# Gates and joins of the next chunk moved under the convolution, and SyncE's order rearranged, in a routed two-layer kernel

## The chip, the cores and the metric

The kernel runs on one core of one Trainium2 chip, in one launch. The metric is the device time of that core in microseconds, as the median over runs. The engines are named PE (TensorE), DVE (VectorE), ACT (ScalarE), POOL (GpSimd) and SP (SyncE); SP and ACT issue ordinary DMAs, each through a queue of its own, and POOL issues the indirect ones.

## The reference, cut to what matters

The input is 16 images of 64 channels and 28 x 28 pixels in float32. Four blocks, each with a residual, are applied in turn:

```python
x = x + _L0_conv_ref(_ln_c(x), ...)   # two binary 3x3 convolutions between three batch norms
t = _to_tokens(x)
t = t + _L0_ffn_ref(_ln_t(t), ...)    # 16 experts, hidden 128, the 2 best of each token
x = _from_tokens(t, x)
x = x + _L1_conv_ref(_ln_c(x), ...)   # sign(x - alpha) convolved with sign(weight), 3x3
t = _to_tokens(x)
t = t + _L1_ffn_ref(_ln_t(t), ...)    # 8 experts, hidden 682, the 2 best of each token
x = _from_tokens(t, x)
```

A token is one pixel with its 64 channels, so there are 12544. Each feed-forward layer takes a softmax over its router's logits, keeps the two best experts of each token, and adds their outputs weighted by two gates. The convolution of the second block works on a whole image, needs the first feed-forward layer's outputs added to it, and is itself followed by the second layer's routing.

## The kernel before, in words

X holds the 16 images in SBUF as 128 partitions (two halves of 64 channels) by 8 images of 784 pixels, 6272 columns. A and B are work buffers of the same shape. The columns are cut in three ways. A group (TGROUPS) is 512 columns, and there are 13 of them. A chunk of the routing (CHUNKS) is 8 or 11 blocks of 128 columns, and there are five. A piece (YPIECES) is what one DMA fetches of a layer's expert outputs: piece 0 is group 0, pieces 1 to 6 hold two groups each (the last one and a quarter).

A feed-forward layer scatters the outputs of each token's two experts to DRAM (y_ffn). When the last scatter has landed, `fetch_outputs` reads them back: SP the outputs of each token's best expert into A, ACT those of the second into B, seven DMAs each, with one semaphore for each piece. `combine` then multiplies A by the first gates (DVE, line 2022) and B by the second ones (POOL, line 672), adds every third group of B onto A on DVE (the join, line 2013; PE then transposes that group once and not twice), transposes the products on PE with a sum in PSUM (line 1099), and adds the result to X on DVE (line 2005).

The second layer's `route` runs over the five chunks. For each one PE, DVE and POOL combine the first layer's groups that complete the chunk's images (`mid_groups(c)`: 4, 3, 1, 3 and 2 groups), then `norm2_conv2(c)` normalizes the chunk's images (2, 2, 1, 2, 1), takes signs, convolves them on PE (18 matmuls to an image, in two banks) and adds the sums to X on DVE (line 1515). Then `token_norm` and `choose` compute the logits, the two experts and the slots of each token. `choose` writes the slot list of the best experts and then that of the second best (line 1711, semaphore slots_found), and after that the gates. POOL dispatches the chunk's rows by these lists, one indirect DMA for 128 tokens and one choice (line 603). PE waits for the second slot list of a chunk before it begins to combine the next.

After the last chunk DVE makes the layer's tables (each expert tile's place, ROT), and the second layer's weights are prepared: SP loads the down weights and the two up weights (lines 459 to 467, 18 DMAs for the latter), fills the padding with zeros, and then waits until PE has transposed the last split up weights (ffn_res_ready, ffn1_split_turned). Only then does it read the places of the first tiles into registers (`find`, line 489), loads the tiles' weights within SBUF (line 509), waits until POOL's dispatches have landed, and loads the token rows (`load_rows`, lines 497 and 500). The experts then run tile by tile on PE (lines 940 and 960).

At the end the second layer's outputs are fetched and combined in the same way, and SP stores X in pairs of images as soon as their groups have been added (line 545). Every engine has a hand-written program of its own, in order, and they meet in semaphores.

Of the kernel before, what the change touches and what calls it, by code (L numbers as in the profile page):

```python
# [13 lines left out]
PIX = H * W  # L14
HALVES = 2
PER = N // HALVES
# [84 lines left out]
def program(nc, x_in, d, out):  # L101
    ctx = ExitStack()
    with ctx:
# [304 lines left out]

        def fetch_outputs(eng, l, k, buf):

            t = l.tag
            for v in range(l.ring):
                eng.wait_ge(sem(f"{t}_scattered{v}"), len(range(v, l.tiles, l.ring)) * l.QS * 16)
            for n, groups in enumerate(YPIECES):
                a, b = groups[0][0], groups[-1][1]
                eng.dma_start(buf[:, a * P:b * P],
                              ybuf[t][k * TOKENS:(k + 1) * TOKENS, :].rearrange("(p n) c -> p (n c)", p=P)[:, a * P:b * P])\
                    .then_inc(sem(f"y_loaded{n}"), 16)
# [3 lines left out]
        def _(sp):  # L422
# [22 lines left out]
            for l in LAYERS:  # L445
# [9 lines left out]
                else:  # L455
# [6 lines left out]
                    for w in range(2):  # L462
                        for e in range(l.E):
                            sp.dma_start(natw()[:, e, w:l.blocks - 1:2, :],  # L464
                                         up_w[t][w][e, 0:l.span, :].rearrange("(k r) c -> r k c", r=l.R))\
                                .then_inc(sem(t + "_up_loaded"), 16)
                        sp.dma_start(natw()[w * l.gap:w * l.gap + l.tail, :, l.blocks - 1, :],
                                     up_w[t][w][:, l.span:l.hidden, :].rearrange("e r c -> r e c"))\
                            .then_inc(sem(t + "_up_loaded"), 16)
# [52 lines left out]

                sp.wait_ge(sem("ffn_res_ready"), nth(l))
                sp.wait_ge(sem(t + "_split_turned"), 2 * l.E * l.K * 2 // 8)
                places = [find(v) for v in range(l.ring)]
# [16 lines left out]
            for j in range(0, PER, 2):  # L542
                sp.wait_ge(sem("ffn1_added"), added((j + 2) * PIX))
                for s in range(HALVES):
                    sp.dma_start(out_v[s, :, j:j + 2, :], X[half(s), j * PIX:(j + 2) * PIX].rearrange("p (j q) -> p j q", j=2))\
                        .then_inc(sem("out_written"), 16)
            sp.wait_ge(sem("out_written"), 16 * PER)
# [576 lines left out]
        def _(act):  # L1124
# [149 lines left out]
            def wide_prep():  # L1274
                l = L1
                t = l.tag
                for e in range(l.E):
                    act.wait_ge(sem(t + "_down_turned"), e + 1)
                    act.activation(W2S(l)[:, e * l.res:(e + 1) * l.res], ps[4 + e % 2][:, 0:l.res], ACT.Copy)\
                        .then_inc(sem(t + "_down_out"), 1)  # L1280
# [147 lines left out]
        def _(dve):  # L1428
# [61 lines left out]
            def norm2_conv2(c):  # L1490
# [31 lines left out]
                for j in images(c):  # L1522
                    sign(j)
                for j in images(c):
                    add(j)
# [196 lines left out]
            def route(l):  # L1722
# [5 lines left out]
                for c, groups in enumerate(CHUNKS):  # L1728
                    if l is L0:
                        block_output(c)  # L1730
                        dve.wait_ge(sem("x1_done"), images(c).stop)
                    else:
                        combine(L0, mid_groups(c))
                        norm2_conv2(c)
                        dve.wait_ge(sem("conv2_bank_free"), 2 * images(c).stop + 2)
# [264 lines left out]
            def combine(l, groups):  # L2000
# [17 lines left out]
                for g in groups:  # L2018
# [8 lines left out]
                    if len(todo) > ADDLAG:  # L2027
                        add(todo.pop(0))
                if joined(groups.stop - 1):
                    join(groups.stop - 1)  # L2030
                for g in todo:
                    add(g)
                dve.wait_ge(sem(t + "_added"), groups.stop)
# [36 lines left out]
```

## Time and profile before

| | |
|---|---|
| median of 3 runs | 1556.18 us (1555.93 to 1557.01) |
| the profiled execution, own time | 1556.54 us |
| its span, first to last instruction | 1554.8 us |
| granted TensorE clock, mean | 0.736 of full speed |
| PE matmuls busy | 945.2 us (61%) |
| DVE busy | 919.9 us (59%) |
| POOL busy | 1059.1 us (68%) |

The profile shows one execution. Times are microseconds from the start of its span. A share of busy time is an average over stages with different limits: layer 0's routing, its experts (about 425 to 727), the second convolution with layer 1's routing (727 to 957), the preparation of layer 1's weights (964 to 1056), its experts (1056 to 1518) and the last combination.

### The profile page before, as it was taken

To read this page: it belongs to the slowest core of one execution; us is meant where nothing else is said; L and a number is where in the kernel's file an instruction comes from. 1 tells how busy PE (TensorE), PEld (TensorE's weight loads), DVE (VectorE), ACT (ScalarE), POOL (GpSimd) and SP (SyncE) were. 2 spreads that over 40 slices of the span, in tenths; PEclk is the share of its full clock that TensorE was granted. 3 is DMA by queue.
4 is the path that set the end of the run, shared out by engine and by line. 5 is a ranking of instruction groups with operands and counts; after the bars stand their busy time and mean duration, and the time that the engine had idled before them with its cause. 6 is when DMAs were issued, how large, how long until landed. Compare 5 with 4: busy or idle time off the path is not lost.

```text
span 1554.8 us, 30861 instructions
## 1 busy us (share of the span) xinstructions
PE 945.2 (61%) x7640; PEld 698.5 (45%) x7641; DVE 919.9 (59%) x1691; ACT 700.3 (45%) x1141; POOL 1059.1 (68%) x1027
## 2 busy tenths in 40 slices
PE   7784344020067767772674542147889889899965
PEld 2342233020044334331353331146778778778855
DVE  4767765640054444442545655436888888888865
ACT  3331222030065555550222221186777787777850
POOL 5000777777667777776275777772888888888884
PEclk9897556555575555555887765558999999999988
DMA  4000000320122222222100002612223223223217
GB/s 92 4 0 0 24 25 26 65 57 28 35 60 67 64 64 63 64 58 103 65 26 21 25 26 49 126 44 51 77 76 83 73 80 82 73 79 79 78 39 249
DMA packets 162849, 93.35 MB, mean 60 GB/s; under 512 B 110414, under 2 KB 144011, under 8 KB 162796
## 3 DMA queue, kind: packets, MB, share of 16 engines
q1 hardware_dynamic: 133980, 59.85, 15.5%
q0 software_dynamic: 26560, 25.97, 5.5%
q10 hardware_dynamic: 2256, 6.87, 1.2%
q8 instruction: 28, 0.46, 0.1%
q14 instruction: 25, 0.20, 0.0%
HBM read 30.06 MB, written 32.34 MB: 40 GB/s over the span
## 4 chain that ended last, share of the span: by engine, by line
PE 37%; POOL 20%; issue 17%; DVE 13%; DMA 5%; ACT 4%; SPq 2%; POOLq 0%; DVEq 0%; ACTq 0%
PE bank L940 14%; POOL rows_ffn L603 13%; PE bank L960 8%; POOL y_ffn L626 7%; PE bank L775 5%; DMA y_ffn<-A,DIS 3%; PE bank L1099 2%; DVE A L346 2%; SPq L464 1%; DMA B<-y_ffn 1%; PE bank L811 1%; ACT WSTK L1300 1%; PE bank L829 1%; PE bank L702 1%; ACT B L1312 1%
## 5 line engine op out<-in xcount | busy, mean ns | idle before, releaser
L603 POOL DMA_INDIRECT rows_ffn<-ROWS,IDX x392 | 399.6, 1019 | 289.4 <-DVE IDX L1711 168.1
L626 POOL DMA_INDIRECT y_ffn<-A,DIS x438 | 476.4, 1088 | 133.6 <-issue 87.6
L940 PE MATMUL bank<-RINS,WSTK 128*128 128x256 f16 x2332 | 286.7, 275 | 26.5 <-DMA IDS<-rows_ffn 15.4
L940 PEld LDWEIGHTS bank<-RINS,WSTK 128*128 x2332 | 222.5, 98 | 58.2 <-issue 29.4
L1312 ACT ACTIVATE B<-bank,SCL 128x1024 f32<-128x1024 f32 x159 | 177.0, 1113 | 88.9 <-PE bank L940 80.2
L960 PE MATMUL bank<-FB,A 128*128 128x128 f16 (+1 forms) x2332 | 157.8, 220 | 33.7 <-DVE A L346 26.7
L1905 DVE SCALAR_TENSOR_TENSOR B<-bank,SCL,B 128x1024 f32<-128x1024 f32 x106 | 136.1, 1284 | 65.2 <-ACT B L1312 37.7
L1318 ACT ACTIVATE A<-B 128x1024 f16<-128x1024 f32 x159 | 166.5, 1047 | 0.7 <-DVE B L1911 0.7
L960 PEld LDWEIGHTS bank<-FB,A 128*128 128x128 f16 (+1 forms) x2332 | 138.7, 98 | 51.4 <-issue 45.8
L346 POOL TENSOR_TENSOR A<-B,A 128x512 f16<-128x512 f32 x106 | 123.8, 1168 | 41.1 <-DVE A L346 38.0
L346 DVE TENSOR_TENSOR A<-B,A 128x512 f16<-128x512 f32 x159 | 141.3, 889 | 3.3
L1026 PE MATMUL bank<-XS,WSTK 128*128 128x256 f16 x452 | 113.0, 401 | 49.2 <-DVE A L1964 45.0
L1015 PE MATMUL bank<-ident,RINS 128*128 128x128 f16 x226 | 41.6, 285 | 122.3 <-DMA RINS<-rows_ffn 89.4
L1964 DVE SCALAR_TENSOR_TENSOR A<-bank,FB,A 128x256 f32<-128x256 f32 x113 | 54.6, 483 | 98.6 <-PE bank L1026 88.8
L1364 ACT ACTIVATE XS<-bank 128x256 f16<-128x256 f16 x113 | 43.3, 383 | 142.3 <-PE bank L1015 141.0
L1015 PEld LDWEIGHTS bank<-ident,RINS 128*128 128x128 f16 x226 | 16.9, 108 | 166.6 <-issue 127.2
L775 PE MATMUL bank<-PAD,CW 128*128 (+1 forms) x432 | 83.1, 357 | 11.9 <-ACT PAD L1185 6.3
L1026 PEld LDWEIGHTS bank<-XS,WSTK 128*128 x452 | 52.1, 116 | 84.9 <-issue 73.1
L1947 DVE TENSOR_SCALAR DIS<-RINS 128x2 uint32<-128x2 int32 x113 | 19.2, 170 | 117.7 <-DMA y_ffn<-A,DIS 117.7
L1099 PE MATMUL bank<-ident,A 128*128 128x128 f32 x196 | 41.2, 328 | 72.9 <-DVE A L2022 30.7
L1042 PE MATMUL bank<-FB,A 128*128 128x128 f16 x452 | 67.7, 301 | 5.1 <-DVE A L1953 5.0
L1099 PEld LDWEIGHTS bank<-ident,A 128*128 128x128 f32 x196 | 34.5, 238 | 75.3 <-issue 71.8
(254 smaller groups left out, 1549.4 us busy)
## 6 DMA issues: line engine op xcount, KB each, us to landing
FB<-RES SPq DMA_DIRECT2D x106, 192.0 KB
RINS<-rows_ffn SPq DMA_DIRECT2D x113, 65.0 KB
y_ffn<-A,DIS POOLq DMA_INDIRECT x438, 2.2
rows_ffn<-ROWS,IDX POOLq DMA_INDIRECT x392, 2.2
A<-y_ffn SPq DMA_DIRECT2D x10, 512.0 KB, 9.8
B<-y_ffn ACTq DMA_DIRECT2D x10, 512.0 KB, 10.4
FB<-RES SPq DMA_DIRECT2D x113, 33.5 KB
X<-in_x SPq DMA_DIRECT2D x8, 392.0 KB, 9.1
```

Of the source, the lines that this page charges most:

```text
L346: return eng.tensor_tensor(dst, HIDW[p][s, cols], high, ALU.subtract)
L603: pool.indirect_dma_start(scr[t], bass.IndirectOffsetOnAxis(ap=IDX[:, k, n:n + 1], axis=0), ROWS[:, n, :], None).then_inc(sem(f"{t}_dispat ...
L626: pool.indirect_dma_start(ybuf[t], bass.IndirectOffsetOnAxis(ap=DI[t][v][:, q:q + 1], axis=0), YG[t][v][:, q, :], None, bounds_check=TOPK ...
L775: m = pe.matmul(ps[bank + u][:, 0:CT], CW[i][:, t, :], PAD[:, bass.ds(j, 1), u * ROWSH + ky:u * ROWSH + ky + ROWSH, kx:kx + W] .rearrange( ...
L940: m = pe.matmul(duo[up_place(v, p, w)][:, h * l.S:(h + 1) * l.S][:, mine], WSTK[:, bass.ds(e[u] * l.stk + (2 * n + part) * P, P)], XSW[v][ ...
L960: m = pe.matmul(ps[6 + v % 2][:, q * P:(q + 1) * P], part[p][0:r, at], w, start=(k == 0 and q == 0 and part is HHW), stop=last, skip_group ...
L1026: m = pe.matmul(ps[1 + 2 * w + parity(u, k)][0:l.sizes[k], 0:l.S], WSTK[:, bass.ds(e * l.stk + ((w * l.K + k) * 2 + part) * l.R, l.sizes[k])],
L1042: m = pe.matmul(ps[5 + u][:, q * P:(q + 1) * P], part[b][0:r, q * P:(q + 1) * P], w, start=(k == 0 and q == 0 and part is HH), stop=(k == ...
L1099: m = pe.matmul(ps[4 + g % 4][:, (i - a) * P:(i - a + 1) * P], buf[:, i * P:(i + 1) * P], ident[:, :], start=(buf is parts[0]), stop=(buf ...
L1312: act.activation(SILW[b], duo[up_place(v, p, 0)], ACT.Silu, scale=SCL[:, 11:12]).then_inc(sem("silu"), 1)
L1318: act.activation(HHW[p], HIDW[p], ACT.Copy).then_inc(sem("hidden_high"), 1)
L1905: dve.scalar_tensor_tensor(HIDW[p], src, SCL[:, 12:13], SILW[b], ALU.mult, ALU.mult)\
```

## The change

Five things are changed.

1. `combine` gets two switches. In the second layer's routing, the gating and the joins of the next chunk's groups stand in DVE's program between the signs and the additions of this chunk's convolution. Ahead of a chunk (other than the first) DVE then only adds.
2. The up weights of layer 1 are loaded by two engines: SP issues the nine DMAs of the first weight, ACT the nine of the second, ahead of its evictions of the transposed down weights.
3. `fetch_outputs` issues pieces 0 and 1, waits until piece 0 has landed on both queues, and then issues the others. This holds for both layers and both queues.
4. SP reads the places of the first tiles ahead of its wait for the weight preparation, and not behind it, in both layers.
5. The result is stored image by image and not in pairs: 16 DMAs of half the size, each as soon as its groups have been added.

```diff
+        def stage_up(eng, w):
+            l = L1
+            for e in range(l.E):
+                eng.dma_start(natw()[:, e, w:l.blocks - 1:2, :],
+                              up_w["ffn1"][w][e, 0:l.span, :].rearrange("(k r) c -> r k c", r=l.R))\
+                    .then_inc(sem("ffn1_up_loaded"), 16)
+            eng.dma_start(natw()[w * l.gap:w * l.gap + l.tail, :, l.blocks - 1, :],
+                          up_w["ffn1"][w][:, l.span:l.hidden, :].rearrange("e r c -> r e c"))\
+                .then_inc(sem("ffn1_up_loaded"), 16)
...
             for n, groups in enumerate(YPIECES):
                 a, b = groups[0][0], groups[-1][1]
+                if n == 2:
+                    eng.wait_ge(sem("y_loaded0"), 32 * nth(l))
                 eng.dma_start(buf[:, a * P:b * P],
...
-                    for w in range(2):
-                        for e in range(l.E):
-                            sp.dma_start(natw()[:, e, w:l.blocks - 1:2, :],
...
+                    stage_up(sp, 0)
...
+                places = [find(v) for v in range(l.ring)]
                 sp.wait_ge(sem("ffn_res_ready"), nth(l))
                 sp.wait_ge(sem(t + "_split_turned"), 2 * l.E * l.K * 2 // 8)
-                places = [find(v) for v in range(l.ring)]
...
-            for j in range(0, PER, 2):
-                sp.wait_ge(sem("ffn1_added"), added((j + 2) * PIX))
+            for j in range(PER):
+                sp.wait_ge(sem("ffn1_added"), added((j + 1) * PIX))
                 for s in range(HALVES):
-                    sp.dma_start(out_v[s, :, j:j + 2, :], X[half(s), j * PIX:(j + 2) * PIX].rearrange("p (j q) -> p j q", j=2))\
-                        .then_inc(sem("out_written"), 16)
-            sp.wait_ge(sem("out_written"), 16 * PER)
+                    sp.dma_start(out_v[s, :, j, :], X[half(s), j * PIX:(j + 1) * PIX]).then_inc(sem("out_written"), 16)
+            sp.wait_ge(sem("out_written"), 16 * HALVES * PER)
...
             def wide_prep():
                 l = L1
                 t = l.tag
+                act.wait_ge(sem("ffn_staging_free"), nth(l))
+                act.wait_ge(sem(t + "_staging_zeroed"), 1)
+                stage_up(act, 1)
                 for e in range(l.E):
...
                 for j in images(c):
                     sign(j)
+                if c + 1 < len(CHUNKS):
+                    combine(L0, mid_groups(c + 1), turned=False)
                 for j in images(c):
                     add(j)
...
-                        combine(L0, mid_groups(c))
+                        combine(L0, mid_groups(c), gate=c == 0)
...
-            def combine(l, groups):
+            def combine(l, groups, gate=True, turned=True):
...
-                for g in groups:
+                for g in groups if gate else ():
                     a, b = TGROUPS[g]
                     if TGROUPS[g] == YPIECES[piece_of(g)][0] or g == groups.start:
                         dve.wait_ge(sem(f"y_loaded{piece_of(g)}"), 32 * nth(l))
...
-                    if len(todo) > ADDLAG:
+                    if turned and len(todo) > ADDLAG:
                         add(todo.pop(0))
-                if joined(groups.stop - 1):
+                if gate and len(groups) and joined(groups.stop - 1):
                     join(groups.stop - 1)
-                for g in todo:
-                    add(g)
-                dve.wait_ge(sem(t + "_added"), groups.stop)
+                if turned:
+                    for g in todo if gate else groups:
+                        add(g)
+                    dve.wait_ge(sem(t + "_added"), groups.stop)
```

## Rows read from the trace of the kernel before

**Rows 1.** The page, part 4: the chain that ended last, by engine.

```profile
PE 37%; POOL 20%; issue 17%; DVE 13%; DMA 5%; ACT 4%; SPq 2%; POOLq 0%; DVEq 0%; ACTq 0%
```

**Rows 2.** Timeline of DVE, 776 to 788: start, us, line, operation, count [idle before <-releaser].

```profile
777.23 0.17 DVE L1711 CAST IDX<-TOKV 128x16 uint32<-128x16 f32 x1
...
778.67 1.98 DVE L2022 TENSOR_TENSOR A<-A,GATES 128x512 f32<-128x512 f32 x3
780.58 0.68 DVE L2013 TENSOR_TENSOR A<-A,B 128x512 f32<-128x512 f32 x1
...
786.59 0.69 DVE L2005 TENSOR_TENSOR X<-X,bank 128x512 f32<-128x512 f32 x1 [1.10 <-PE bank L1099]
```

**Rows 3.** Timeline of PE, 776 to 788.

```profile
779.49 0.77 PE L1099 MATMUL bank<-ident,A 128*128 128x128 f32 x2 [5.84 <-DVE A L2022]
```

**Rows 4.** Timeline of POOL, 815 to 830.

```profile
826.64 0.95 POOL L603 DMA_INDIRECT rows_ffn<-ROWS,IDX  x1 [8.71 <-DVE IDX L1711]
```

**Rows 5.** Groups by line, POOL, 826 to 1048: count | busy, mean ns | idle before.

```profile
L603 POOL DMA_INDIRECT rows_ffn<-ROWS,IDX x164 | 168.1, 1025 | 58.5 <-issue 46.0 <-DVE IDX L1711 8.7 <-POOL ROWS L617 2.5
```

**Rows 6.** Timeline of POOL, 1000 to 1050, two of its dispatches.

```profile
1002.73 6.39 POOL L603 DMA_INDIRECT rows_ffn<-ROWS,IDX  x1 [0.31 <-issue]
...
1046.00 0.96 POOL L603 DMA_INDIRECT rows_ffn<-ROWS,IDX  x1 [0.31 <-issue]
```

**Rows 7.** Timeline of DVE, 985 to 1018.

```profile
1002.26 6.03 DVE L1865 TENSOR_TENSOR B<-B,SCP 128x5632 f32<-128x5632 f32 x1
```

**Rows 8.** The chain that ended last, in order of time, 1038 to 1060.

```profile
1038.55 2.54 PE bank L910 x22
```

**Rows 9.** Timeline of SP's DMA issues, 960 to 1060.

```profile
966.71 12.43 SPq L464 DMA_DIRECT2D B<-in_L_ffn_w  x8
...
1045.74 5.20 SPq L509 DMA_DIRECT2D FB<-RES  x8
1051.16 1.21 SPq L497 DMA_TRANSPOSE RINS<-rows_ffn  x1
```

**Rows 10.** Timeline of PE, 1036 to 1058.

```profile
1056.53 1.88 PE L940 MATMUL bank<-RINS,WSTK 128*128 128x256 f16 x8 [15.45 <-DMA IDS<-rows_ffn]
```

**Rows 11.** Timeline of all engines, 405 to 432 (layer 0's dispatch and first token load).

```profile
420.38 0.96 POOL L603 DMA_INDIRECT rows_ffn<-ROWS,IDX  x1 [0.30 <-issue]
422.77 4.40 SPq L504 DMA_DIRECT2D RINS<-rows_ffn  x8
```

**Rows 12.** Timeline of DVE, 749 to 760 (the second convolution of chunk 0).

```profile
752.08 0.57 DVE L1506 TENSOR_SCALAR PAD<-A 128x784 bf16<-128x784 f32 x1
753.91 0.57 DVE L1515 SCALAR_TENSOR_TENSOR X<-bank,X 128x392 f32<-128x392 f32 x1 [1.25 <-PE bank L775]
755.44 0.56 DVE L1515 SCALAR_TENSOR_TENSOR X<-bank,X 128x392 f32<-128x392 f32 x1 [0.96 <-PE bank L775]
```

**Rows 13.** Timeline of DVE, 727 to 744 (the combination ahead of chunk 0).

```profile
731.25 1.57 DVE L2022 TENSOR_TENSOR A<-A,GATES 128x512 f32<-128x512 f32 x1 [22.16 <-DMA B<-y_ffn]
734.05 2.14 DVE L2022 TENSOR_TENSOR A<-A,GATES 128x512 f32<-128x512 f32 x2 [1.22 <-DMA B<-y_ffn]
736.60 1.04 DVE L2022 TENSOR_TENSOR A<-A,GATES 128x512 f32<-128x512 f32 x1 [0.41 <-DMA B<-y_ffn]
737.57 1.53 DVE L2013 TENSOR_TENSOR A<-A,B 128x512 f32<-128x512 f32 x1
```

**Rows 14.** DMA issues, 725 to 750: count, KB each, median us to landing.

```profile
A<-y_ffn SPq DMA_DIRECT2D x5, 512.0 KB, 9.9
```

**Rows 15.** Timeline of DVE, 1538 to 1556, then line 545's issues and landings.

```profile
1547.14 0.88 DVE L2005 TENSOR_TENSOR X<-X,bank 128x512 f32<-128x512 f32 x2 [0.21 <-PE bank L1099]
...
L545 SPq DMA_DIRECT2D out<-X x8: 595/608/1460, 1536.2 to 1548.7; - x8
...
DMA to landing us min/median/max: 3.8/4.6/5.7
```

**Rows 16.** Timeline of POOL, 727 to 760 (its products of layer 0).

```profile
745.40 3.41 POOL L672 TENSOR_TENSOR B<-B,GATES 128x512 f32<-128x512 f32 x4 [0.38 <-DMA B<-y_ffn]
```

More of the change, by code:

```diff
@@ L461, in _ @@
                         .then_inc(sem(t + "_down_loaded"), 16)
-                    for w in range(2):
-                        for e in range(l.E):
-                            sp.dma_start(natw()[:, e, w:l.blocks - 1:2, :],
[L465 to L469, printed above, removed]
+                    stage_up(sp, 0)
                 sp.wait_ge(sem("ffn_tables"), nth(l))
```

## The prediction

> **What bounds the kernel now.** I read the page's chain of what ended last first: by engine it is a mixture, PE 37% and POOL 20% [rows 1], so no engine's share says what the change is worth, and each stage has to be read by itself. The change touches four places: the start of the second layer's routing (from 727 us), the five routing chunks with the second convolution (731 to 957), the second layer's weight preparation up to the first expert matmul (964 to 1056), and the end of the kernel (from 1518). The expert loop between 1056 and 1518 is not touched; it starts and ends earlier by what the stages ahead of it gain.
>
> For the handover from one chunk to the next I read the timelines of DVE and PE. DVE writes the second slot list of chunk 0 until 777.40, finishes the gates, multiplies three groups of outputs and joins one of them [rows 2]. PE sits idle until the first product is there and starts its transposes at 779.49 [rows 3]; DVE's last addition ends at 787.28 [rows 2]. So PE waits about 2 us for work that does not depend on this chunk's routing.
>
> For the end of the routing stage I read POOL. Each chunk's two slot lists let POOL dispatch its rows, one indirect DMA per 128 tokens. POOL is idle before chunk 1's list and starts at 826.64 [rows 4]. From there to the end it issues 164 of them, busy 168.1 us, with 46 us of issue between and only the 8.7 us ahead of the first spent waiting for a slot list [rows 5]: it has a backlog, and no later slot list holds it up. Its last one starts at 1046.00 [rows 6]. Meanwhile the other chain (route, tables, weights) ends with PE's last transposes at 1041.09 [rows 8]; SP then reads eight places until 1045.74, issues eight weight loads, and issues the first token load at 1051.16 [rows 9]. PE starts the experts at 1056.53 [rows 10]. In layer 0, where SP had nothing else to do, its first token load came 2.39 us after the start of POOL's last dispatch [rows 11]. The same lag puts POOL's readiness in layer 1 at 1046.00 + 2.39 = 1048.39. **The two chains end within 2.8 us of each other, so whatever shortens the preparation by more than 2.8 us shows POOL's dispatch as the new bound.**
>
> **The change part by part.**
>
> *Reading the places earlier.* 1045.74 - 1041.09 = 4.65 us leave SP's path [rows 8, 9]. With this edit alone the weight loads would end at 1050.9 - 4.65 = 1046.3, under POOL's 1048.39. Its worth is therefore not 4.65 but 1051.16 - 1048.39 = **2.8 us**, and everything else that shortens the preparation is worth nothing further.
>
> *Gates and joins during the convolution, chunk 0 to 1.* Taken out of the handover: PE can start 0.16 us (779.49 less the end of the first of three gates, 778.67 + 0.66) after the second slot list, at 777.56 instead of 779.49: 1.93 us [rows 2, 3]. DVE's remaining gate arithmetic ends before PE's first group is transposed. Put in: three gates and a join, 2.59 us by the same rows, between the last sign, which ends at 752.65, and the first addition, which waits for PE until 753.91 anyway [rows 12]. The first addition then ends at 752.65 + 2.59 + 0.57 = 755.81. The additions follow PE bank by bank, 1.53 us apart (753.91, 755.44); PE is done with its second bank just before 755.44 and then wants the first one again, so at about 755.4 [rows 12]: PE loses some 0.5 us with the latency of the wait. Net 1.93 - 0.5 = **1.4 us**, and this one counts fully, since it brings forward the slot list that starts POOL's unbroken 164 dispatches. Bounds: PE's transposes run at the low clock first (the x2 rows of 0.77 us); if the granted clock rises no earlier in time than before, half of the lead is lost (0.7); if a whole handover ran at the rate of its last part, about 2.5 us more would come. I take 1.4 because it needs no change of clock.
>
> *The same, chunks 1 to 4.* By rows 2 each handover loses at least the 1.27 us from list to first gate and a gate of 0.66, so three more are worth at least 5.8 us to DVE and PE. POOL is busy with its backlog all that while [rows 5], so these gains end up as DVE and SP waiting for POOL: **0 us**. The cover is POOL's queue; were it gone they would count.
>
> *Weights of layer 1 over two queues.* SP's first eight up loads take 12.43 us to issue, against 5.20 for the eight weight loads of the experts [rows 9]: SP is held by the transfers ahead, not by the issuing. ACT now issues half; nine issues stand ahead of its evictions of the transposed down weights. Whether this gains (up to the 12.43) or costs (up to the same 12.43, if ACT is held as long as SP was), the preparation has the 4.65 + 1.4 + 5.8 us of the edits above, less the 2.8 that count, and the first 9 us of a loss are hidden by POOL: **0 us**, bounds 0 and -3.
>
> *POOL's own rate.* While DVE's 6.03 us product ran, one dispatch took 6.39 us instead of 0.96 [rows 6, 7]. That product moves earlier but stays inside POOL's run, so the loss of 5.4 us stays, give or take one dispatch of 1.26 us by where it falls: 0, bounds -1 and +1. The Trainium skill (SBUF — State Buffer, Who interferes with whom) says that a VectorE instruction with two SBUF inputs contends with a GpSimd instruction that reads SBUF, and that the second to issue blocks until the first is done. By that rule the moved gates are no heavier on POOL than before, and chunk 1's four, now run while POOL has nothing to do, even spare chunk 0's dispatch up to 2.6 us; that dispatch ended 8.7 us before it was needed, so the sum is the same. The trace agrees with the blocking (6.39 beside 6.03).
>
> *Third and later output pieces held until the first has landed* (both layers). Now pieces 1 and 2 let DVE go on at 734.05 and 736.60, 2.55 us apart [rows 13], for 1 MB over the two queues. Held to about 731.3, the third piece starts while the second (until 734) still moves, so I take 0. Bounds: nothing gained beyond the waits of 0.4 us at the third piece, and a loss up to the median landing of such a piece, 9.9 us after its issue [rows 14]: 741.2 instead of 736.6. The Trainium skill (DMA: Bandwidth & Descriptors, Queues, rings and completion order) says that each engine takes a ring's descriptors in order; by that rule the later pieces never delayed the first, and the hold can only cost. I give that outcome its own case below.
>
> *Output image by image.* The last addition ends at 1548.02, the last store is issued at 1548.7 and lands 5.7 us later, against 3.8 at the least [rows 15]. Before, two images (four stores of the DMA engines' time) hang on the last addition; after, image 6 goes a little over 1 us earlier and the last two stores carry half as much. With the shortest landing 1.9 us are gained, less some 0.1 for the doubled issues: **1.8 us**, bounds 0.5 and 2.5.
>
> **Sum.** 2.8 + 1.4 + 1.8 = 6.0 us. The profiled execution took 1556.54 us (span 1554.8); 1556.54 - 6.0 = 1550.5. The median of the runs shown is 0.36 lower, so the forecast for the median is **1550.2 us**, 0.39% faster. About 0.2% (3.1 us) is what a measurement of this kernel can tell from no change.
>
> **The rivals.**
>
> 1. *The clock helps too.* If the granted clock rises earlier in the first handover, up to 2 us more reach POOL's start: 1548.3. For it: the transposes start closer behind the previous PE work. Against: the other three handovers show the same slow first part.
> 2. *The gates land in POOL's way.* Next to POOL's own products a gate takes 1.57 us, not 0.66, and a join 1.53 [rows 13]. POOL's products of layer 0 end at 748.81 [rows 16], 3.8 us before the moved gates. If the hold makes POOL's last pieces late by more than that, three gates and a join take 6.2 us, the first addition starts at 758.9 and PE's second image is 4.1 us late instead of 0.5: 1550.2 + 3.6 = 1553.8, no change to be told.
> 3. *Slower: the hold.* If the third piece lands its full 9.9 us after the delayed issue, it is 4.6 us late, once ahead of the routing and once in the final combination: 1550.2 + 9.2 = 1559.4. It turns the sign when the two delays together exceed 6.0, about 3 us each. Against it: the 9.9 contains the queueing behind the earlier pieces.
> 4. *Nothing arrives but the tail*, if something other than POOL or the places read (the token loads themselves) starts the experts: 1556.2 - 1.8 = 1554.4. Against it: layer 0's 2.39 us.
>
> **How the numbers follow.** Forecast 0.62, rival 1 0.14, rival 2 0.08, rival 3 0.06, rival 4 0.10. Forecast and rival 1 are faster by more than 0.2% (below 1553.1), save 0.01 of the forecast for a loss in the split; rivals 2 and 4 are within; rival 3 is slower: 0.75, 0.19, 0.06. The forecast's own range, from 0.7 to 2.5 for the handover, one dispatch either way and the bounds of the tail, is 1548.2 to 1552.6. For 8 in 10 it reaches below to 1547.4 (rival 1 with the better tail) and above to 1553.9, which takes in rival 2.
>
> **What would show it.** Right: POOL's first dispatch of chunk 1 near 825.2, its last near 1044.6 with no wait for a slot list after the first; SP's eight weight loads finished some 10 us before it; the first token load about 2.4 us behind it, and PE's experts from about 1052.4; PE's transposes right behind each second slot list; the last store landing about 4 us after the last addition. Wrong: POOL's last dispatch more than 2 us off, a first token load that follows the weight loads instead of POOL, or the third output piece letting DVE go on later than about 737.5.

## The result, and the profile after

The changed kernel takes **1552.07 us** (median of 8 runs, 1550.37 to 1556.23), the kernel before, run beside it, 1556.93 us (8 runs, 1554.29 to 1559.58): ratio **0.9969** with an interval of 0.9959 to 0.9979, so 0.31% faster by more than the 0.2% that can be told. The forecast was 1550.2 us, range 1547.4 to 1553.9, faster with 0.75. The time lies in the range, 1.9 us above the forecast (0.75 of it lies in the kernel before, 1556.93 in these runs and 1556.18 in those shown). That is not because every step held: one of them failed, others erred in both directions, and that the errors nearly cancel is in part luck.

The profiled execution took 1552.9 us (span 1551.1). Its span, cut at the events that the prediction names, beside that of before (own times: 1556.54, span 1554.8):

| stretch (each from the end of the one above) | before | after | difference | forecast |
|---|---|---|---|---|
| to the last scatter of layer 0 | 725.20 | 727.22 | +2.02 | 0 |
| to POOL's first dispatch of chunk 1 | 101.44 | 100.59 | -0.85 | -1.4 |
| to POOL's last dispatch | 219.36 | 218.40 | -0.96 | 0 (±1) |
| to the first token load | 5.16 | 2.35 | -2.81 | -2.8 |
| to PE's first expert matmul | 5.37 | 5.17 | -0.20 | 0 |
| to the last scatter of layer 1 | 459.45 | 459.44 | -0.01 | 0 |
| to the end of the last addition | 32.04 | 33.61 | **+1.57** | 0 |
| to the end of the span | 6.78 | 4.32 | -2.46 | -1.8 |

The first row is no effect of the change: nothing ahead of that scatter differs, and over the 14 profiled executions of this study it lies anywhere from 724.25 to 731.39. So one profile against one profile misleads by several us, and below each stretch is measured from its own start. The expert loop, which the change does not touch, is 459.4 to 459.6 in all of them.

The chain that ended last, by engine and then by line (answering to [rows 1]):

```profile
PE 33%; POOL 31%; issue 18%; DVE 9%; DMA 5%; ACT 2%; SPq 1%; POOLq 1%; DVEq 0%; ACTq 0%
POOL rows_ffn L608 24%; PE bank L945 15%; PE bank L965 8%; POOL y_ffn L631 7%; PE bank L780 4%; DMA y_ffn<-A,DIS 2%; DVE A L346 2%; DMA B<-y_ffn 1%; PE bank L1104 1%; ACT B L1320 1%; PE bank L707 1%; PE bank L713 1%; PE bank L816 1%; DVE STATS L1475 0%; PE bank L1031 0%
```

POOL rises from 20% to 31%: the chain into the second layer's experts now runs over POOL's dispatches and no longer over the weight preparation. The timeline of SP in the changed kernel shows why (start, us, line, operation, count; answering to [rows 9]; line 413 loads half of the up weights, line 515 the experts' weights, line 503 the tokens):

```profile
966.05 16.42 SPq L413 DMA_DIRECT2D B<-in_L_ffn_w  x8
...
1040.24 5.20 SPq L515 DMA_DIRECT2D FB<-RES  x8
1048.56 1.21 SPq L503 DMA_TRANSPOSE RINS<-rows_ffn  x1
```

The weight loads end at 1045.44, and SP then waits; before, the token load followed them after 0.2 us. The timeline of POOL gives the other side (idle before and its releaser in brackets; answering to [rows 4], [rows 6] and [rows 16]):

```profile
740.33 5.01 POOL L677 TENSOR_TENSOR B<-B,GATES 128x512 f32<-128x512 f32 x4 [1.50 <-DMA B<-y_ffn]
...
748.27 3.41 POOL L677 TENSOR_TENSOR B<-B,GATES 128x512 f32<-128x512 f32 x4 [0.56 <-DMA B<-y_ffn]
...
827.81 0.95 POOL L608 DMA_INDIRECT rows_ffn<-ROWS,IDX  x1 [4.46 <-DVE IDX L1721]
...
1002.06 5.98 POOL L608 DMA_INDIRECT rows_ffn<-ROWS,IDX  x1 [0.30 <-issue]
...
1046.21 0.96 POOL L608 DMA_INDIRECT rows_ffn<-ROWS,IDX  x1 [0.30 <-issue]
```

The last dispatch starts at 1046.21, after the weights are through, and the token load comes 2.35 us behind it: the lag of layer 0 [rows 11], 2.39, almost to the digit. From line 608's group over that stretch, answering to [rows 5], POOL again waits for a slot list only once:

```profile
L608 POOL DMA_INDIRECT rows_ffn<-ROWS,IDX x164 | 167.6, 1022 | 54.2 <-issue 46.3 <-DVE IDX L1721 4.5 <-POOL ROWS L622 2.5
```

The handover, on DVE (answering to [rows 13], [rows 12], [rows 2] and, at the end, [rows 15]):

```profile
733.34 1.57 DVE L2032 TENSOR_TENSOR A<-A,GATES 128x512 f32<-128x512 f32 x1 [22.23 <-DMA B<-y_ffn]
735.79 2.14 DVE L2032 TENSOR_TENSOR A<-A,GATES 128x512 f32<-128x512 f32 x2 [0.88 <-DMA B<-y_ffn]
740.28 0.69 DVE L2032 TENSOR_TENSOR A<-A,GATES 128x512 f32<-128x512 f32 x1 [2.35 <-DMA B<-y_ffn]
...
755.25 0.57 DVE L1514 TENSOR_SCALAR PAD<-A 128x784 bf16<-128x784 f32 x1
755.74 1.89 DVE L2032 TENSOR_TENSOR A<-A,GATES 128x512 f32<-128x512 f32 x3
757.54 0.69 DVE L2023 TENSOR_TENSOR A<-A,B 128x512 f32<-128x512 f32 x1
758.14 1.03 DVE L1523 SCALAR_TENSOR_TENSOR X<-bank,X 128x392 f32<-128x392 f32 x2
...
781.76 0.17 DVE L1721 CAST IDX<-TOKV 128x16 uint32<-128x16 f32 x1
...
1526.34 0.69 DVE L2032 TENSOR_TENSOR A<-A,GATES 128x512 f32<-128x512 f32 x1 [2.68 <-DMA B<-y_ffn]
...
1545.90 0.88 DVE L2015 TENSOR_TENSOR X<-X,bank 128x512 f32<-128x512 f32 x2 [0.21 <-PE bank L1104]
```

and on PE (answering to [rows 3] and [rows 10]):

```profile
754.09 3.23 PE L780 MATMUL bank<-PAD,CW 128*128 128x392 bf16 x18 [0.16 <-DVE PAD L1514]
758.85 3.21 PE L780 MATMUL bank<-PAD,CW 128*128 128x392 bf16 x18 [1.53 <-DVE X L1523]
...
781.99 0.80 PE L1104 MATMUL bank<-ident,A 128*128 128x128 f32 x2 [3.81 <-DVE IDX L1721]
...
1053.73 2.53 PE L945 MATMUL bank<-RINS,WSTK 128*128 128x256 f16 x11 [13.72 <-DMA IDS<-rows_ffn]
```

Three things are to be seen. The moved gates and the join stand between the last sign and the first addition, and PE's transposes start 0.23 us after the second slot list (781.76) and not 2.26 us after it. The price stands on PE: it waited 1.53 us for that addition between two images. And the third output piece (the third line on DVE, and the one of layer 1 at 1526.34) makes DVE wait 2.35 and 2.68 us, where it was 0.41 before [rows 13].

That last point is the hold. The stretches of 0.5 us behind the landing of the first piece, in the changed kernel (last columns: granted clock, busy share of the DMA engines, GB/s):

```profile
734.70:735.20 0.50, 0.04 (x1) 0.07 (x1) 0.21 (x1) 0.00 (x0) 0.00 (x0) 0.50 0.69 180
735.20:735.70 0.50, 0.50 (x2) 0.50 (x3) 0.00 (x0) 0.00 (x0) 0.00 (x0) 0.50 0.40 147
735.70:736.20 0.50, 0.50 (x5) 0.50 (x4) 0.41 (x1) 0.00 (x0) 0.37 (x1) 0.50 0.74 238
736.20:736.70 0.50, 0.50 (x4) 0.50 (x4) 0.50 (x2) 0.00 (x0) 0.50 (x1) 0.50 0.79 262
736.70:737.20 0.50, 0.50 (x4) 0.50 (x3) 0.50 (x1) 0.00 (x0) 0.50 (x1) 0.50 0.88 336
737.20:737.70 0.50, 0.50 (x5) 0.50 (x4) 0.50 (x1) 0.00 (x0) 0.50 (x2) 0.50 1.04 418
```

For 2.5 us the transfers run at 147 to 336 GB/s where they reach 418 right after: in this execution the queues run low before the released pieces are under way. How much of the delay comes from that is taken up at hold_fourth.

At the end of the kernel, line 551's stores (duration min/median/max, first and last start; then issue to landing), answering to [rows 15]:

```profile
L551 SPq DMA_DIRECT2D out<-X x16: 467/596/609, 1530.6 to 1547.7; - x16
...
DMA to landing us min/median/max: 2.7/3.0/6.2
```

A store of one image lands in 3.0 us, one of two took 4.6.

### The profile page after: what moved, and what is told of

It reads as the page before. It is cut to its first block, busy times and chain, and to the rows that moved or that the text cites. A ratio compares the mean times of both kernels' runs of the same rounds, so it can differ in the third digit from the quotient of the medians.

```text
span 1551.1 us, 30870 instructions
## 1 busy us (share of the span) xinstructions
PE 951.5 (61%) x7640; PEld 701.9 (45%) x7641; DVE 919.3 (59%) x1691; ACT 700.4 (45%) x1141; POOL 1060.1 (68%) x1027
## 4 chain that ended last, share of the span: by engine, by line
PE 33%; POOL 31%; issue 18%; DVE 9%; DMA 5%; ACT 2%; SPq 1%; POOLq 1%; DVEq 0%; ACTq 0%
POOL rows_ffn L608 24%; PE bank L945 15%; PE bank L965 8%; POOL y_ffn L631 7%; PE bank L780 4%; DMA y_ffn<-A,DIS 2%; DVE A L346 2%; DMA B<-y_ffn 1%; PE bank L1104 1%; ACT B L1320 1%; PE bank L707 1%; PE bank L713 1%; PE bank L816 1%; DVE STATS L1475 0%; PE bank L1031 0%
## 5 line engine op out<-in xcount | busy, mean ns | idle before, releaser
L780 PEld LDWEIGHTS bank<-PAD,CW 128*128 128x128 bf16 x432 | 44.8, 105 | 53.9 <-issue 19.0
```

Source lines behind the costliest of these rows:

```text
L780: m = pe.matmul(ps[bank + u][:, 0:CT], CW[i][:, t, :], PAD[:, bass.ds(j, 1), u * ROWSH + ky:u * ROWSH + ky + ROWSH, kx:kx + W] .rearrange( ...
```

## The experiments

The theory: POOL is the new bound ahead of the experts; the gates, the stores and the end of the weight preparation give; the hold takes back. The rivals: the loss comes from the gates or the split; or the hold costs nothing and the gains were smaller. Each was timed against the kernel before on the same chip, which gives the ratio of the table; the stretches beside it (us) are from its profile.

| kernel | ratio (interval) | scatter to chunk 1 | chunk 1 to last dispatch | end of weight loads less last dispatch | last dispatch to token load | layer 1: scatter to third gate | to last addition | to end of span |
|---|---|---|---|---|---|---|---|---|
| before | 1 | 101.44 | 219.36 | +4.94 | 5.16 | 11.36 | 32.04 | 6.78 |
| after | 0.9969 (0.9959–0.9979) | 100.59 | 218.40 | -0.77 | 2.35 | 13.17 | 33.61 | 4.32 |
| no_hold | 0.9959 (0.9945–0.9972) | 99.31 | 218.09 | -5.26 | 2.33 | 11.61 | 32.30 | 4.55 |
| hold_only | 1.0008 (0.9997–1.0018) | 99.80 | 220.09 | +3.63 | 3.85 | 13.06 | 33.42 | 6.69 |
| places_only | 0.9994 (0.9984–1.0005) | 99.07 | 219.16 | -0.78 | 2.35 | 11.36 | 32.07 | 6.66 |
| gates_only | 0.9980 (0.9970–0.9990) | 99.97 | 217.87 | -1.19 | 2.34 | 11.21 | 31.89 | 6.75 |
| places_gates | 0.9982 (0.9972–0.9991) | 99.16 | 219.46 | -6.48 | 2.34 | 11.56 | 32.27 | 6.68 |
| store_only | 0.9986 (0.9975–0.9997) | 100.30 | 219.72 | +4.93 | 5.14 | 11.53 | 32.22 | 4.41 |
| split_only | 0.9995 (0.9986–1.0005) | 101.22 | 219.42 | +0.11 | 2.40 | 11.36 | 32.06 | 6.69 |
| hold_fourth | 0.9972 (0.9962–0.9983) | 100.46 | 218.80 | -2.82 | 2.34 | 11.25 | 31.95 | 4.43 |
| scalar_only | 0.9991 (0.9981–1.0001) | 100.20 | 216.29 | +6.55 | 6.77 | 11.35 | 32.05 | 6.60 |
| no_hold_scalar | 0.9946 (0.9932–0.9960) | 98.72 | 215.11 | +1.58 | 2.87 | 11.26 | 31.97 | 4.36 |
| hold_scalar | 0.9959 (0.9946–0.9972) | 98.52 | 216.07 | -3.42 | 2.34 | 13.20 | 33.31 | 4.65 |
| no_hold_scalar_b | 0.9937 (0.9923–0.9952) | 101.18 | 215.20 | -3.35 | 2.33 | 11.58 | 32.29 | 4.34 |

**The hold, taken out and alone.** no_hold is the changed kernel without these two lines, hold_only the kernel before with them:

```diff
             for n, groups in enumerate(YPIECES):
                 a, b = groups[0][0], groups[-1][1]
-                if n == 2:
-                    eng.wait_ge(sem("y_loaded0"), 32 * nth(l))
```

> The changed kernel without the hold of the third and later output pieces; everything else as changed. Theory (the hold makes the third piece late by about 1.6 us in layer 0 and 1.8 us in layer 1, and both delays reach the end): about 3.4 us faster than the changed kernel, so 8 us faster than the kernel before (ratio 0.995), with DVE's gate of group 3 about 7.2 us after the last scatter's landing ends instead of 9, and 0.4 us of wait ahead of it instead of 2.4 to 2.7. Rival (the delay is absorbed, because DVE is bound by its own products behind the third piece): the same time as the changed kernel, ratio 0.997.

> The kernel before with the hold alone. Theory: 3.4 us slower than before (ratio 1.0022); of the layer 0 part all 1.6 reach the experts' start, because both POOL's dispatch and the weight preparation hang on it. Rival (absorbed): ratio 1.000.

Measured: 1550.16 us without the hold; with it alone 1558.32 us, ratio 1.0008. By time alone neither is told from its neighbour. By the profiles the third piece is late wherever the hold is. DVE's gate on it in layer 0 starts 12.66 to 13.06 us after the last scatter in the three kernels with it and 11.19 to 11.64 in the ten without it (hold_fourth is neither); in layer 1 13.06 to 13.20 against 11.21 to 11.61. DVE of no_hold, to be set against the third line of DVE above:

```profile
738.55 1.04 DVE L2030 TENSOR_TENSOR A<-A,GATES 128x512 f32<-128x512 f32 x1 [0.41 <-DMA B<-y_ffn]
```

**The places alone, the gates alone, both.**

```diff
+                places = [find(v) for v in range(l.ring)]
                 sp.wait_ge(sem("ffn_res_ready"), nth(l))
                 sp.wait_ge(sem(t + "_split_turned"), 2 * l.E * l.K * 2 // 8)
-                places = [find(v) for v in range(l.ring)]
```
```diff
                     sign(j)
+                if c + 1 < len(CHUNKS):
+                    combine(L0, mid_groups(c + 1), turned=False)
...
-                        combine(L0, mid_groups(c))
+                        combine(L0, mid_groups(c), gate=c == 0)
```

> The kernel before with the places read ahead of the wait, alone. Theory (the experts start at the later of POOL's last dispatch plus 2.4 us and SP's last weight load; the two are 2.8 us apart): 4.65 us leave SP's path, 2.8 us reach the end, ratio 0.9982, and the first token load follows POOL's last dispatch by 2.4 us. Rival 1 (POOL's dispatch does not bound): 4.65 us, ratio 0.9970. Rival 2 (the token loads or something else starts the experts): nothing, ratio 1.000.

> The kernel before with the gates and joins moved under the convolution, alone. Theory: the four handovers shorten by about 10 us together, but only what brings POOL's first dispatch of chunk 1 forward (1.4 to 2.2 us) and the 2.8 us between the two chains reach the end: 4.2 to 5 us, ratio 0.9970, with SP's weight loads done before POOL. Rival (POOL does not bound): 9 to 10 us, ratio 0.9938. Rival (the gates hold up the convolution as much as they save): ratio 1.000.

> The kernel before with two edits, the places read ahead and the gates moved. Theory (the later of two chains, and POOL's dispatch is the later one with either edit alone): the two gains do not add up; 4.2 to 5 us as with the gates alone, ratio 0.9970. Rival (they are independent): the sum of both alone, 7 us or more, ratio 0.9953.

Measured: 0.9994, 0.9980, 0.9982. They do not add, and the column of the weight loads says why. Each edit alone is enough to bring them to an end before POOL's last dispatch (-0.78, -1.19); both together only make SP wait longer (-6.48) for the same dispatch. The gates alone are worth what the two are.

**The stores alone.**

```diff
-            for j in range(0, PER, 2):
-                sp.wait_ge(sem("ffn1_added"), added((j + 2) * PIX))
+            for j in range(PER):
+                sp.wait_ge(sem("ffn1_added"), added((j + 1) * PIX))
```

> The kernel before with the result stored image by image, alone. Theory: about 2.4 us from the last addition's end to the span's end, as the two traces show (6.8 us before, 4.3 us after), ratio 0.9984; nothing else moves. Rival (the earlier stores slow the fetch of the later output pieces): under 1 us, ratio 0.9995.

Measured: 0.9986. From the last addition to the end of the span 4.41 us; it is 4.32 to 4.65 in the seven kernels that have the edit and 6.60 to 6.78 in the other seven: 2.3 us on the means.

**The split alone.**

```diff
-                    for w in range(2):
-                        for e in range(l.E):
-                            sp.dma_start(natw()[:, e, w:l.blocks - 1:2, :],
+                    stage_up(sp, 0)
...
+                stage_up(act, 1)
```

> The kernel before with the up weights of layer 1 loaded over SP's and ACT's queues, alone. Theory (the transfers limit, on the same 16 engines): the stretch from the first weight load to DVE's first reduction stays at 24 us give or take 0.5, the time is the same, ratio 1.000. Rival (two queues move more): the preparation ends up to 10 us earlier, and 2.8 us of that reach the end, ratio 0.9982.

Measured: 0.9995. From the first weight load to DVE's first reduction of the up weights 23.18 us against 23.98 before: two queues move the same bytes in nearly the same time.

**The hold one piece later.** If the dip comes from too little being queued, a third piece in the queue should fill it:

```diff
-                if n == 2:
+                if n == 3:
                     eng.wait_ge(sem("y_loaded0"), 32 * nth(l))
```

> The changed kernel with the hold moved by one piece: pieces 0 to 2 are issued at once, the third piece no longer waits, the fourth and later ones do. Theory (the third piece is late because only the second one is queued when the first lands, and its transfer does not outlast the way from the landing to the next transfer, so that the DMA engines run short): with two pieces queued they do not; third gate 11.4 us after the last scatter in both layers, no dip in the moved GB/s, fourth piece on time, ratio 0.9959 as without the hold. Rival (a piece that is issued late always comes late by 1.5 us, whatever is queued ahead): the third gate at 11.4, but the fourth piece some 1.5 us late, last addition about 33.5 us after the last scatter as with the hold, ratio 0.9969.

Measured: the third gates are back at 11.18 and 11.25 us, the last addition ends 31.95 us after the scatter and not 33.45 (mean of the three with the hold), so no later piece is late either. The same stretches behind the first piece's landing, in this kernel:

```profile
736.90:737.40 0.50, 0.50 (x4) 0.50 (x4) 0.00 (x0) 0.00 (x0) 0.00 (x0) 0.50 1.02 418
737.40:737.90 0.50, 0.50 (x4) 0.50 (x4) 0.34 (x1) 0.00 (x0) 0.30 (x1) 0.50 0.97 401
737.90:738.40 0.50, 0.50 (x4) 0.50 (x3) 0.50 (x2) 0.00 (x0) 0.50 (x1) 0.50 1.00 410
```

No dip: 401 to 418 GB/s. So it is shown that the delay comes with a hold that leaves one piece in the queue and not with one that leaves two; the rival, that any late issue lands late, is out. That the dip is what makes the delay is not shown. In layer 0 of hold_scalar the third gate is as late (12.89 us after the scatter), and its lowest stretches are these:

```profile
738.60:739.10 0.50, 0.00 (x0) 0.00 (x0) 0.30 (x1) 0.00 (x0) 0.00 (x0) 0.50 1.05 352
739.10:739.60 0.50, 0.45 (x2) 0.48 (x3) 0.00 (x0) 0.00 (x0) 0.00 (x0) 0.50 0.92 360
739.60:740.10 0.50, 0.50 (x4) 0.50 (x4) 0.32 (x1) 0.00 (x0) 0.28 (x1) 0.50 0.88 360
```

Against 418 GB/s they lack 0.09 MB, some 0.2 us of transfers, where the gate is 1.5 us late. From the scatter to that gate 3.70 MB were moved (287 GB/s over 12.89 us), in no_hold 3.23 MB (282 over 11.47): more, and yet the third piece was not complete. The two DMAs of a piece count its semaphore up by 32 in all, and DVE waits for the last count. Here 30 of the 32 lie within 11.21 us of the scatter and the last two at 12.70 and 12.87; in layer 0 of no_hold the last is at 11.45. Over both layers of the three kernels with the hold the 16th count comes at 10.87 us on the mean, against 10.62 in the ten kernels without it; the last comes at 12.99 against 11.38. So half of the piece is nearly on time, and DVE waits for parts of it that stay behind while bytes of later pieces go ahead. Why they stay behind is open.

The times decide nothing here: 0.9972 lies nearer to the rival's 0.9969 than to the theory's 0.9959, but its interval overlaps with that of no_hold (0.9945 to 0.9972).

**POOL's rate.** If POOL bounds the stage, a faster POOL must show. The product that stops one of its dispatches [rows 6, 7] is done with one tensor input and scalars for each partition instead of two tensors:

```diff
-                dve.tensor_tensor(nat, nat, SCP[:, :].rearrange(...).to_broadcast([P, l.E, l.blocks, C]), ALU.mult)
+                for w in range(2):
+                    link(dve.tensor_scalar(nat[:, :, w:l.blocks - 1:2, :], nat[:, :, w:l.blocks - 1:2, :],
+                                           SCL[:, 8 + w:9 + w], None, ALU.mult))
+                dve.tensor_scalar(nat[:, :, l.blocks - 1, :], nat[:, :, l.blocks - 1, :], SCP[:, l.blocks - 1:l.blocks], None, ALU.mult)
```

no_hold_scalar is no_hold with this edit:

> The changed kernel without the hold, and with DVE's 6.03 us product of the up weights (two inputs in SBUF) made as three products with a scalar for each partition (one input in SBUF); the values are the same. Theory (POOL's dispatch bounds, and this product stops it for 5 us): the dispatch next to it takes under 4 us and not 6, POOL's last one comes 2 to 5 us earlier, and the experts start by as much earlier as SP's chain allows (it is 3 us ahead): 2 to 5 us faster than without the hold alone, ratio 0.992 to 0.994 against the kernel before. Rival (POOL's long dispatch has another cause): the same as without the hold alone.

scalar_only is the kernel before with this edit alone. Its expectation was written for the changed kernel with hold and scalar product, which ran afterwards as hold_scalar, so it does not apply to what ran here:

> The changed kernel with its hold, and the second up-weight product as three products by a scalar operand. Theory (the hold makes the third output piece late in both layers by 1.5 us and both delays reach the end): some 2.9 us longer than the version with the scalar product and without the hold (ratio 0.9946), so about 0.9962 against the kernel before, third gate of layer 1 some 13.1 us after the last scatter. Rival (what the delays cost is covered by other waits, and the traces show a loss that does not arrive): 0.9946, no difference to the version without the hold. The long dispatch beside DVE's product is about 2.7 us in either case.

Measured: no_hold_scalar 1548.33 us, 0.9946. That is 1.8 us below no_hold where the theory said 2 to 5, and the two intervals overlap, so the stretches have to show it. POOL there, and DVE's product:

```profile
998.48 2.70 POOL L606 DMA_INDIRECT rows_ffn<-ROWS,IDX  x1 [0.30 <-issue]
```
```profile
997.87 3.18 DVE L1874 TENSOR_SCALAR B<-B,SCL 128x2560 f32<-128x2560 f32 x2
```

The dispatch takes 2.70 us, not 6.39, and from chunk 1's first dispatch to the last it is 215.1 and 215.2 us (no_hold_scalar and no_hold_scalar_b), not 218.1. The dispatch is still stopped: it ends at 1001.18, 0.13 us after the two products shown (997.87 + 3.18). What was gained is that they are shorter than the 6.03 us product, and not that POOL runs freely beside them. A second dispatch, of 3.40 or 3.41 us, remains in all 14 executions beside a DVE product of 3.40 us with two tensors (line 1880 in the kernel before).

In the kernel before the same edit gains nothing (0.9991): POOL is 3.1 us faster there too, but SP ends last:

```profile
1049.22 5.20 SPq L509 DMA_DIRECT2D FB<-RES  x8
1054.64 1.21 SPq L497 DMA_TRANSPOSE RINS<-rows_ffn  x1
```

The token load stands 6.77 us behind POOL's last dispatch. Before the change the stage was bound by SP, after it by POOL, and each side's edit pays only where that side is the bound.

**The hold, compared directly.** The version with the scalar product, with and without the hold, side by side on one chip:

> The changed kernel, hold and all, with the second up-weight product as three products by a scalar operand. Theory (the hold makes the third output piece late in both layers by 1.5 us, and both delays reach the end): 2.9 us longer than the same kernel without the hold, which runs beside it; third gate of layer 1 some 13.1 us after the last scatter, last addition some 33.5 us after it. Rival (the delays are covered by other waits and do not arrive): no difference between the two.

> The same kernel without the hold, run beside the one with it for the direct comparison. By its earlier run a ratio of 0.9946 to the kernel before (0.9932 to 0.9960); third gate of layer 1 some 11.4 us after the last scatter, last addition some 32.1 us after it, first token load under 3 us behind POOL's last dispatch.

Measured: 1552.91 against 1549.26 us, 3.65 us apart, from five and six runs; ratios to the kernel before 0.9959 (0.9946 to 0.9972) and 0.9937 (0.9923 to 0.9952), whose intervals overlap a little. That leans to the theory's 2.9 without settling it. Third gates of layer 1 at 13.20 and 11.58, last additions at 33.31 and 32.29.

## Why the prediction came out as it did

**The bound (right).** "Whatever shortens the preparation by more than 2.8 us shows POOL's dispatch as the new bound": shown by SP's wait, by the 2.33 to 2.35 us between POOL's last dispatch and the token load in all eight kernels whose weight loads end 0.7 us or more ahead of it, and by places_gates.

**The places (mis-sized).** 2.8 us was read off one execution. In the four kernels with neither this edit nor the gates nor the scalar product, the token load came 5.16, 5.14, 3.85 and 2.40 us after POOL's last dispatch, where 2.35 is the lag: what can be won there is 0 to 2.8 us, 1.8 on the mean, and it goes to whichever edit comes first. (The last two of the four, hold_only and split_only, have an edit of their own ahead of that point. But one and the same kernel also differs: the weight loads end 1.58 us after POOL's last dispatch in no_hold_scalar and 3.35 us before it in no_hold_scalar_b.) Timed alone it gave 0.06%, 0.9 us, not told from none.

**Gates and joins, chunk 0 to 1 (mis-sized, then partly made good).** From the second slot list of chunk 0 to POOL's first dispatch of chunk 1 took 48.57 to 49.45 us in five kernels with neither gates nor hold, 46.08 to 47.87 in six with the gates and no hold on the third piece: 2.25 us less on the means, for 1.93. But from the scatter to that list it was 50.50 to 52.03 and became 52.50 to 53.31: 1.6 us more, for 0.5. PE's wait of 1.53 us above is that loss. I had PE finish its first image when the second addition began, 755.4, some 2.8 us after the last sign; it finished at 757.32 (754.09 + 3.23), 1.5 us after the last sign (755.25 + 0.57), since the additions run behind their bank. Net 0.65 us instead of 1.4, just under the lower bound of 0.7, and on the means alone: the whole stretch takes 99.07 to 101.44 us in the five kernels and 98.72 to 101.18 in the six. Rival 2 did not occur: POOL's last product of layer 0 ended at 751.68, 4.1 us before the moved gates, which took 1.89 us for three.

**Chunks 1 to 4, and the split (right in the sum).** The handovers got shorter, and the end shows nothing of it beyond the bound. The preparation's lead was "some 10 us", where the prediction's own terms (1050.94 less 4.65, 1.4 and 5.8, against a last dispatch near 1044.6) give 5.5; it was 0.77 in this execution and 5.26 to 6.48 in no_hold and places_gates. Most of what is missing in this execution goes with the granted clock: from chunk 1's second slot list to chunk 2's it took 44.71 us at 0.61, no_hold 40.87 at 0.71, with 105 matmul records in each. The split gave 0.8 us that POOL hid.

**POOL's rate (inside its bound).** 219.55 us on the mean of five kernels without the gates and the scalar product, 218.52 in five with the gates: 1.0 us gained where I took 0 ± 1; what makes it is not shown. The long dispatch stayed, 5.98 us. The Trainium skill (SBUF — State Buffer, Who interferes with whom) says that a VectorE product with both inputs in SBUF contends with GpSimd's reads, and infers that it does not stall descriptor generation. The trace agrees with the first and not with the second for these indirect DMAs: a dispatch took 6.39 us beside a product of 6.03 with two tensors. The measurement decides.

**The hold (the step that failed).** "Held to about 731.3, the third piece starts while the second (until 734) still moves, so I take 0." The second did still move, but the third was complete too late all the same. On the means 1.5 us were lost at the gate in layer 0 and 1.7 in layer 1; the last addition came 1.33 later. That is rival 3's outcome at a third of its price of 4.6, and the sign that I had named for it came: with the drift of 2.02 taken off, the third gate of layer 0 began at 738.3, later than 737.5. The Trainium skill (DMA: Bandwidth & Descriptors, Queues, rings and completion order) says that each DMA engine consumes the descriptors of a ring in order, from which the prediction concluded that later pieces never delayed the first. The trace agrees: the first gate came 5.9 to 6.1 us after the scatter with the hold and 5.7 to 6.3 without it. Only the second piece gained, some 0.4 us.

**The stores (mis-sized).** 2.3 us for 1.8: the last stores carry half, and they land in 3.0 us, under the 3.8 that I took as the least.

**The sum.** The preparation 1.8, gates 0.65, POOL 1.0, stores 2.3: 5.75 us without the hold, where the time of no_hold says 6.4 (4.4 to 8.6). With it, the three comparisons say 1.2 (hold_only), 1.6 (after against no_hold) and 3.65 us (side by side) less, 2.1 on the mean; none of the three is clear of zero by itself. Set against the forecast's 6.0: places 1.0 less, gates 0.75 less, POOL 1.0 more, stores 0.5 more, hold 2.1 less, in sum 3.65, where the time says 4.8 (3.3 to 6.4). The other four errors nearly cancel (-0.25); the loss by the hold, put at nothing, does not. The forecast's own range, 1548.2 to 1552.6, is narrower than its bounds added up, which give 1547.4 to 1553.2 with 1 us for a dispatch; the time lies in both.

**Open.** The 1.33 us of the hold at the end are shown. Whether its 1.5 us in layer 0 arrive is not: they reach chunk 0's slot list (53.8 and 54.5 us after the scatter against 52.8 with the gates and no hold), but POOL's chunk 1 begins no later (98.5 and 100.6 against 98.7 to 101.2), where the clock moves the time by more (below). Nor is it settled why parts of the third piece stay behind, or whether hold_fourth is slower than no_hold at all.

## What to carry to other kernels

Where two chains end within a few us of each other, the first edit on the later one takes all that is to be had, the next takes nothing, and the size of the prize changes from execution to execution: read it from several, or name it as a range. A wait that holds back queued transfers has a price that depends on what it leaves in the queue: with one piece left the next was complete 1.5 us late, with two it was on time. The moved bytes do not always show this, so look at when the last part of a piece is counted. When the bound has moved, look for the edit that was worthless before: the scalar product gained nothing in the old kernel and, without the hold, makes the fastest version here, 0.9946 and 0.9937 of the time before.

## What was not expected of the hardware

The granted clock of one stretch differs between executions of nearly the same program, and the stretch's length follows it. From chunk 0's second slot list to POOL's chunk 1, in hold_scalar and in no_hold_scalar_b (length; busy PE, PEld, DVE, ACT, POOL; granted clock):

```profile
785.16:829.91 44.75, 27.57 (x155) 19.49 (x155) 26.33 (x64) 11.36 (x19) 31.69 (x35) 0.81 0.09 24
```
```profile
784.59:832.46 47.87, 30.68 (x155) 22.59 (x155) 26.35 (x63) 11.36 (x19) 32.23 (x34) 0.75 0.08 23
```

The same 155 matmul records, 3.11 us less PE time, 3.12 us less in all. In the eight executions with the gates it took 44.75 to 46.43 us at 0.79 to 0.81 (five of them) and 47.47 to 47.87 at 0.75; in the six without, 49.40 to 49.45 at 0.74 (four) and 48.26 to 48.57 at 0.78. So the clock moves as much here as the edit does, and rival 1 has something in it, in some executions: 0.79 and more came with the gates only. At nearly the same clock, 0.75 and 0.74, the gates leave 1.7 us less on the means. What decides in which was not tried.

The profile's landings of the output pieces need care. SP's DMA of a piece and ACT's count the same semaphore up, by 16 each, and the profile puts the first 16 counts down to SP's and the last 16 to ACT's. So these two rows, and the 9.9 us of [rows 14], are no times of two queues: they say when half of a piece and when the whole of it was counted. In layer 1 of the changed kernel (count, KB each, median us from issue to landing; answering to [rows 14]):

```profile
A<-y_ffn SPq DMA_DIRECT2D x5, 512.0 KB, 7.1
B<-y_ffn ACTq DMA_DIRECT2D x5, 512.0 KB, 10.3
```

Without the hold it was 9.7 and 10.7 us (no_hold). With the hold the whole of a piece is counted 3.2 us after its half, without it 1.0 us; the "DMA B" that DVE waits for in the rows above is the last count, on whichever queue it fell. What spreads the counts was not tried.
